# Moving the skip product, the output projection and the output store to other steps of a Mamba scan

### Which function is being tuned?

```python
def _mamba(x, in_w, conv_w, conv_b, xproj_w, dt_w, dt_b, A_log, D, out_w):
    xz = jnp.einsum('bld,ed->ble', x, in_w)
    u, z = jnp.split(xz, 2, axis=-1)
    ...
    u = jax.nn.silu(jnp.swapaxes(u_c, 1, 2))      # after the causal convolution, 4 taps
    x_dbl = jnp.einsum('bld,ed->ble', u, xproj_w)
    dt = jax.nn.softplus(jnp.einsum('blr,dr->bld', x_dbl[..., :DT_RANK], dt_w) + dt_b)
    ...
    dA = jnp.exp(dt[..., None] * A)
    dBu = dt[..., None] * Bm[:, :, None, :] * u[..., None]
    def step(h, ins):
        dA_t, dBu_t, C_t = ins
        h = dA_t * h + dBu_t
        y = jnp.einsum('bdn,bn->bd', h, C_t)
        return (h, y)
    ...
    y = jnp.swapaxes(ys, 0, 1) + u * D
    y = y * jax.nn.silu(z)
    return jnp.einsum('bld,ed->ble', y, out_w)
...
    out_fwd = _mamba(xn, f_...)
    out_bwd = _mamba(xn[:, ::-1, :], b_...)[:, ::-1, :]
    return res + out_fwd + out_bwd
```

### What was edited?

The skip product u * D, two matmuls a half-pass, leaves the addition of state 10 and goes ahead of the addition of state 0, where it now starts the accumulation. The output projection of the previous half-pass is issued in step 8 instead of step 7. On ScalarE, the wait for that projection and the store of its result move from step 9, around the decay, to step 10, behind the decay and behind that step's piece of the front. `sum_up` keeps its place.

```diff
--- before.py
+++ after.py
@@ -234,7 +234,6 @@
 
     NROW = FP_ROWS + DR + NS
     LAG, BUF = 3, 4
-    SKIP_AT = 10
     with ExitStack() as ctx:
         A = Alloc(nc, ctx, "m_")
 
@@ -423,15 +422,15 @@
                 def add_state(u, n, d):
 
                     pe.wait_ge(s["hc_ready"], NS * u + n + 1)
-                    if n == 0 and due(CH * u):
-                        pe.wait_ge(s["y1_ready"], CH * u)
-                    if n == SKIP_AT:
+                    if n == 0:
                         pe.wait_ge(s["us_ready"], CH * (u + 1))
+                        if due(CH * u):
+                            pe.wait_ge(s["y1_ready"], CH * u)
+                        for c in range(CH):
+                            mm(py[:, c, :], skip[:, d, c, :], us[d][:, c, :], start=True, stop=False)
                     for c in range(CH):
                         ins = mm(py[:, c, :], S.ident[:, :], hc[n % BUF][:, c, :],
-                                 start=n == 0, stop=n == NS - 1)
-                        if n == SKIP_AT:
-                            mm(py[:, c, :], skip[:, d, c, :], us[d][:, c, :], start=False, stop=False)
+                                 start=False, stop=n == NS - 1)
                     ins.then_inc(s["y_mm"], 1)
 
                 def project_out(u, g, d, fronts):
@@ -473,7 +472,7 @@
                             add_state(u, n - LAG, d)
                         elif not first:
                             add_state(u - 1, NS + n - LAG, 1 - d)
-                        if n == 7 and not first:
+                        if n == 8 and not first:
                             project_out(u - 1, g if d else g - 1, 1 - d, nxt)
                     if not nxt:
                         for n in range(NS - LAG, NS):
@@ -622,19 +621,19 @@
                         act.wait_ge(W.loaded, W.all())
                     for n in range(NS):
                         N = NS * u + n
-                        add = n == 9 and not (isinstance(u, int) and u == 0)
-                        if add:
-                            act.wait_ge(s["o_mm"], u)
                         if n + 1 < NS:
                             decay(u, n + 1, d)
                         elif nxt:
                             decay(u + 1, 0, 1 - d)
+                        if n == 4 and not (isinstance(u, int) and u == 0):
+                            sum_up(u - 1, 1 - d)
+                        add = n == 10 and not (isinstance(u, int) and u == 0)
+                        if add:
+                            act.wait_ge(s["o_mm"], u)
+                        if nxt:
+                            nxt(n)
                         if add:
                             store_x(u - 1, g if d else g - 1)
-                        if n == 4 and not (isinstance(u, int) and u == 0):
-                            sum_up(u - 1, 1 - d)
-                        if nxt:
-                            nxt(n)
                         if n == 6:
                             gate_in(u, d)
                     if not nxt:
```

### What does the profiler show before the change?

How to read it: one execution, slowest core, us unless ns; L and a number is a source line. 1 busy time by engine, 2 the same in 40 slices (tenths; PEclk the granted TensorE clock), 3 DMA queues, 4 the chain that set the end, 5 groups by cost and what they waited for, 6 DMA issues and landing times. The chain is left out here.

```text
span 2365.5 us, 44200 instructions
## 1 busy us (share of the span) xinstructions
PE 2038.3 (86%) x13760; PEld 1270.3 (54%) x13760; DVE 1850.8 (78%) x2871; ACT 1408.7 (60%) x2582; POOL 1430.0 (60%) x1094
## 2 busy tenths in 40 slices
PE   3898888898888886699987895899999989999596
PEld 1343343334433332477754783566666656777486
DVE  5999999999999999477766342888888876777544
ACT  4667666767676765266655452566666655665364
POOL 4788888878888887323337564555666542332656
PEclk7999999999999999799989897999999998999598
DMA  4222222222222222200011331000000001000442
GB/s 123 76 77 74 75 76 72 75 75 75 75 73 76 73 76 75 76 12 12 12 40 60 99 89 33 10 9 9 9 9 9 5 3 59 11 12 11 169 137 68
DMA packets 104423, 130.71 MB, mean 55 GB/s; under 512 B 33668, under 2 KB 65718, under 8 KB 103632
## 3 DMA queue, kind: packets, MB, share of 16 engines
q1 hardware_dynamic: 95600, 111.19, 16.1%
q0 software_dynamic: 8192, 17.59, 2.1%
q10 hardware_dynamic: 512, 0.53, 0.1%
HBM read 111.16 MB, written 25.20 MB: 58 GB/s over the span
## 5 line engine op out<-in xcount | busy, mean ns | idle before, releaser
L830 POOL TENSOR_TENSOR m_hc<-m_h,m_cs 128x1024 f32<-128x1024 f32 x256 | 602.8, 2359 | 166.8 <-DVE m_h L740 161.4
L740 DVE TENSOR_TENSOR_SCAN m_h<-m_da,m_pdb 128x1024 f32<-128x1024 f32 x256 | 585.2, 2286 | 27.4 <-DVE m_pdb L712 3.9
L431 PE MATMUL m_py<-m_hc,ident 128*128 128x512 f32 x1024 | 493.0, 602 | 1.7 <-POOL m_hc L830 1.7
L615 ACT ACTIVATE m_da<-m_dt,m_aneg 128x508 f32<-128x508 f32 x512 | 332.5, 709 | 124.9 <-DVE m_h L740 100.9
L712 DVE TENSOR_TENSOR m_pdb<-m_du,m_pdb 128x1024 f32<-128x1024 f32 x256 | 309.1, 1208 | 11.0 <-POOL m_du L806 9.1
L431 PEld LDWEIGHTS m_py<-m_hc,ident 128*128 128x128 f32 x1024 | 193.9, 192 | 209.1 <-issue 199.9
L1083 ACT ACTIVATE x_prT<-x_pt 77x512 f32<-77x512 f32 x256 | 138.2, 587 | 135.2 <-PE x_pt L985 134.4
L1199 POOL TENSOR_TENSOR x_kd<-x_kT,x_hm 128x308 f32<-128x308 f32 x64 | 45.1, 705 | 277.9 <-ACT x_v_raw L1095 277.9
L420 PE MATMUL m_pdb<-m_bcrow,m_sel 96*128 96x512 bf16 x256 | 100.1, 392 | 127.8 <-DVE m_h L740 126.6
L2078 POOL TENSOR_TENSOR d_r<-d_mean_sq,minus_half 128x20 f32<-128x20 f32 x32 | 113.6, 3550 | 108.8 <-DVE d_mean_sq L2049 108.8
L420 PEld LDWEIGHTS m_pdb<-m_bcrow,m_sel 96*128 96x128 bf16 x256 | 25.0, 98 | 268.6 <-DVE m_h L740 246.6
(11 more groups left out here) (308 smaller groups left out, 4469.6 us busy)
## 6 DMA issues: line engine op xcount, KB each, us to landing
m_cs<-crow SPq DMA_DIRECT2D x256, 256.0 KB, 3.1
f_row<-f_sorted SPq DMA_DIRECT2D x24, 400.0 KB, 3.4
c_row<-c_sorted SPq DMA_DIRECT2D x40, 144.0 KB
d_back<-c_routed SPq DMA_DIRECT2D x32, 128.0 KB, 2.1
f_sorted<-in_F_blank SPq DMA_DIRECT2D x9, 400.0 KB, 6.2
cw_gud<-in_C_gud SPq DMA_DIRECT2D x1, 3456.0 KB
x<-in_x SPq DMA_DIRECT2D x8, 256.0 KB, 4.3
fw_w<-in_F_w SPq DMA_DIRECT2D x1, 2048.0 KB, 8.6
```

The costliest lines, as they stand in the source:

```text
L431: ins = mm(py[:, c, :], S.ident[:, :], hc[n % BUF][:, c, :], start=n == 0, stop=n == NS - 1)
L615: A_(dst, src, ACT.Exp, scale=aneg[:, d, c, n:n + 1]).then_inc(s["da_ready"], 1)
L740: V.tensor_tensor_scan(h[n % BUF][:, way], da[n % BUF][:, d:d + CH * GT][:, way], pdb[:, b:b + 2, :].rearrange("p c t -> p (c t)")[:, way] ...
L830: P.tensor_tensor(hc[n % BUF][:, :, :], h[n % BUF][:, :].rearrange("p (c t) -> p c t", c=CH), bc(cs[n % BUF][:, :], 1, CH), ALU.mult).then ...
```

### How fast was the old version?

| | |
|---|---|
| time, median of 3 runs | 2364.59 us (2359.75 to 2367.24) |
| time of the profiled execution | 2367.24 us |
| its span | 2365.5 us |
| TensorE busy (matmul) | 2038.3 us, 86% |
| VectorE busy | 1850.8 us, 78% |
| ScalarE busy | 1408.7 us, 60% |
| GpSimd busy | 1430.0 us, 60% |
| mean granted TensorE clock | 0.941 of full |

### What was predicted before the run?

The prediction took VectorE to bound the Mamba stage, at 3.50 us a step and 894.3 us in all. From 2364.6 us it took 1 to 3 us off, for 2363 us, with a range of 2355 to 2371 us.

### What happened to the run time?

Slower: a run takes 0.68% more time than it did.

| | before | after |
|---|---|---|
| time, median of the runs timed together | 2362.54 us | 2376.86 us |
| time of the profiled execution | 2367.24 us | 2378.2 us |
| span of the profiled execution | 2365.5 us | 2376.2 us |
| start of the last of the 256 scans | 955.1 us | 969.0 us |
| mean granted TensorE clock | 0.941 | 0.935 |

The ratio is 1.0068, with a 95% interval of 1.005 to 1.0087: slower by some 14 us. The last scan of the Mamba stage starts 13.9 us later, so the loss lies in that stage.

The account below looks back on a forecast made before the run.

Parts of the forecast that it names:

- prediction of no change: Whole kernel: 2363 us forecast, with chance 0.77 of a time within 0.3% of before.
- VectorE sets the pace, 3.50 us a step, and little idle time is left to win: Mamba stage: scan 2.29 us plus multiply 1.21 us a step; reachable idle time is the multiply's 1.9 us wait for TensorE.
- The projection one step later removes the 0.23 us wait: Output projection, issued behind the next spread of B: the wait at 593.01 goes, saving about 2 to 4 us over 15 half-passes.
- The skip product fits into the steps of the convolution taps with 0.7 us to spare: TensorE's tap steps: about 1.7 us more work, spread ending near 585.0, wanted at 585.70, so nothing waits at full clock.
- The late store holds the dt projection back from 597.00 to about 598.5, and as the step-size chain hardly moves, this costs nothing: ScalarE's store, one step later: dt projection delayed until about 598.5; ScalarE had work in between, so the step-size chain hardly moves.
- a risk of the tap steps: TensorE's tap steps: a clock drop uses up the 0.7 us slack, for about 2382 us; slower by over 0.3%: 0.12.
- The way to a slower kernel: Tap or projection steps: VectorE waits 1 to 1.5 us in most of 15 half-passes, about 2382 us; slower chance 0.12.
- The rival that the later dt projection makes the projection steps overfull: Projection steps: VectorE waits 1 to 1.5 us in most of 15 half-passes, about 2382 us; slower by over 0.3%: 0.12.

### Why the prediction of no change was wrong

**The main cause.** ScalarE's store of the projected output moved from step 9 of a half-pass to step 10, behind the two row copies of that step. The dt projection, which overwrites the PSUM tile that the store reads, had to wait for it, and TensorE stood idle for 1.5 to 1.7 us ahead of it in all 14 half-passes of the Mamba stage that store a projection beside a later dt projection. Two things followed. What stood behind the dt projection in TensorE's order, above all the spread of B (the matmul that writes what VectorE's multiply of step 12 reads), moved back by about 2 us: its end from 6.8 to 8.8 us behind the scan of step 9, where VectorE needs it at 9.2 us. And in ten of 14 half-passes the granted clock fell to half speed behind the idle gap, to a mean of 0.59 to 0.76 over the next 7 us, which took the last 0.4 us and 0.6 to 2.1 us more. It took both: the four half-passes that kept full clock had the delay and no wait. VectorE, which sets the pace of the stage, waited 14.1 us for TensorE instead of 1.9 us; the kernel took 2376.9 us instead of 2362.5 us. With the store alone moved, the kernel took 2381.1 us (ratio 1.0069); with all of the change but the store ahead of the row copies, 2361.0 us (0.9986); with the late store kept but the idle gap filled, by the addition of state 7 going ahead of the dt projection, 2364.7 us (1.0005).

**VectorE sets the pace, 3.50 us a step, and little idle time is left to win: right.** The best of the kernels, the change with the store put ahead of the row copies, had no multiply wait for TensorE left at all and gained 3.5 us (ratio 0.9986, interval 0.9974 to 0.9999).

**The projection one step later removes the 0.23 us wait: right, but its worth was put too high.** The wait behind the projection is gone from the changed kernel. The forecast took it as 2 to 4 us over 15 half-passes; the kernel before had it in eight of them, 1.9 us in all. Beside the moved skip product the later place is even needed: with the skip product moved alone, and the projection left in step 7, that wait was 0.5 to 0.6 us in each of 14 half-passes, and the kernel took 2372.0 us (1.0033).

**The skip product fits into the steps of the convolution taps with 0.7 us to spare: right for those steps.** In the changed kernel the tightest of these spreads ended 0.7 to 0.8 us ahead of the end of the scan that VectorE was running, and no kernel waited there. What was overlooked is that a backlog of 0.3 us is still there at the output projection; it costs only where the projection keeps its old step.

**The late store holds the dt projection back from 597.00 to about 598.5, and as the step-size chain hardly moves, this costs nothing: this is the step that failed.** The delay was 2.0 to 2.2 us, not 1.5 us, since the store now also stands behind the row copies (1.3 us), which wait for GpSimd. The larger error was to follow only the consumer of dt. That chain indeed hardly matters: with the dt projection just as late but no gap ahead of it, the scans' waits for the decays came to 4.4 us, against 1.0 us in the changed kernel, and the time was that of before. The cost came on TensorE's own queue, through the spread behind the stalled matmul. The Trainium skill, in "PSUM — Partial Sum Buffer", section "Engine vs sequencer instructions", says that matmuls start and complete in program order; the trace agrees, with a spread that started at 669.70, behind the stalled dt projection and the slowed addition. The prediction added up work and left out the order.

**The clock was named only as a risk of the tap steps.** It fell elsewhere: behind the new idle gap. In one profiled execution of each kernel, the half-passes with a drop at this place were 4 of 14 in the kernel before, 4, 2 and 0 in the three other kernels without the gap, and 10, 14 and 14 in the three with it. The Trainium skill, in "TensorE: Matmul & The Clock Gate", "Part 1: The HAM clock gate (the "warmup" mystery)", says that a monitor sets the clock by how busy the engine has been recently; the higher counts behind the gap fit that, and the drops of the kernel before, which had no gap, show that the gap isn't the only occasion. In the kernel before, the same drop to 0.76 did no harm, as the spread still ended by 8.5 us, ahead of the 9.2 us at which it was wanted.

**The way to a slower kernel was named in part.** The rival that the later dt projection makes the projection steps overfull, with waits of 1 to 1.5 us in most half-passes and 2382 us, was close in place and size to what happened; slower by over 0.3% got a chance of 0.12. The steps weren't overfull: the changed kernel's steps fit at full clock. They were emptied by a wait and then run slower.

**What stays open.** Why the clock falls in some half-passes and not in others with the same gap isn't settled. Nor is it shown whether the moved skip product makes the loss smaller. With it, the waits were 14.1 us, and without it 24.6 us, in one profiled execution each, and a shorter gap (1.5 to 1.7 us against 1.8 to 2.0 us) and fewer drops (10 against 14) go with it; but the ratios, 1.0068 and 1.0089, have intervals that overlap (1.005 to 1.0087 and 1.0067 to 1.0112).

### What carries over to other kernels?

When an instruction that frees a buffer moves later on one engine, don't stop at the instruction that needs the buffer: look at everything queued behind it on its own in-order engine, and find the first item there that the pacing engine needs. Where the release can't come earlier, put independent work of the stalled engine ahead of the wait; here swapping two blocks in one step was worth all of the 14 us. Slack that is measured at full clock must be held against the slower clock as well, above all where the change itself makes a gap.

### What did the runs show of the hardware?

A gap of some 1.5 to 2.0 us in TensorE's work, once in a half-pass of some 57 us, went with a lower granted clock behind it in 38 of 42 cases (10, 14 and 14 of 14), and without the gap the drop came at the same place in 10 of 56 (4, 4, 2 and 0). A drop to half speed doubled an addition from 1.88 to 3.78 us. The gap alone isn't enough: four half-passes of the changed kernel kept full clock behind it. With the gap filled by work that stood behind it, the mean granted clock from 60 to 950 us was 1.00; with the gap it was 0.96 to 0.97, and in the kernel before 0.99.
